# Router counts and the second norm's product moved between engines in a fused attention and mixture-of-experts kernel

## The edit

The carried counts of G3, the difference of the two maxima and the counts of P3 are computed by GpSimd, each sum after a wait for the one before it. The second norm becomes four ScalarE passes (scale by the root) and one GpSimd product with g2, at a new step HG in head 3, position 6. In P2 two products become one and a sum and a maximum become one maximum; the one-hot of the chosen expert moves from P3 to the end of P2. The places of all other steps are unchanged. The diff, without the changed waits on TensorE:

```diff
+    put(3, 6, ("HG", -1, 0))
...
 # gpsimd, body
+                    if kind == "G3":
+                        pool.wait_ge(s_top, at("top", "G2", rel, 0))
+                        if b + rel > 0:
+                            pool.wait_ge(s_share, b + rel)
+                        nc.gpsimd.tensor_tensor(tk[:, 0, :, 0], mx[:, 1, :], mx[:, 0, :], ALU.subtract).then_inc(s_dif, 1)
+                        nc.gpsimd.tensor_copy(ohc[:, 0], carry[:, :, :])
+                        link(nc.gpsimd.tensor_tensor(ohc[:, 1], carry[:, :, :], oh[:, 0], ALU.add))
+                        for n in range(2, NT):
+                            link(nc.gpsimd.tensor_tensor(ohc[:, n], ohc[:, n - 1], oh[:, n - 1], ALU.add))
+                        nc.gpsimd.tensor_tensor(carry[:, :, :], ohc[:, NT - 1], oh[:, NT - 1], ALU.add).then_inc(s_oh, 1)
+                        pool.wait_ge(s_oh, at("oh", "G3", rel, 0))
+                    if kind == "P3":
+                        pool.wait_ge(s_chosen, at("chosen", "P2", rel, 0))
+                        nc.gpsimd.tensor_copy(pickc[:, 0], pcarry[:, :])
+                        link(nc.gpsimd.tensor_tensor(pickc[:, 1], pcarry[:, :], pick[:, 0], ALU.add))
+                        for n in range(2, NT):
+                            link(nc.gpsimd.tensor_tensor(pickc[:, n], pickc[:, n - 1], pick[:, n - 1], ALU.add))
+                        nc.gpsimd.tensor_tensor(pcarry[:, :], pickc[:, NT - 1], pick[:, NT - 1], ALU.add).then_inc(s_pick, 1)
+                        pool.wait_ge(s_pick, at("pick", "P3", rel, 0))
+                    if kind == "HG":
+                        pool.wait_ge(s_scaled, at("scaled", "H1R", rel, 0))
+                        nc.gpsimd.tensor_tensor(xf, xf, row("g2").unsqueeze(1).to_broadcast([P, NT, D]), ALU.mult).then_inc(s_xf, 1)
...
 # scalar, body
+                    elif kind == "H1R":
+                        if b + rel > 0:
+                            act.wait_ge(s_scat, 16 * NT * (b + rel))
+                        act.wait_ge(s_rstd, at("rstd", "H1S", rel, 0))
+                        for n in range(NT):
+                            last = nc.scalar.activation(xf[:, n, :], h1[:, n, :], ACT.Copy, scale=st[:, 7, n:n + 1])
+                        last.then_inc(s_scaled, 1)
...
 # vector, body
-                    elif kind == "H1R":
...
-                        for n in range(NT):
-                            last = v.scalar_tensor_tensor(xf[:, n, :], h1[:, n, :], st[:, 7, n:n + 1], row("g2"),
-                                                          ALU.mult, ALU.mult)
...
-                    elif kind == "G3":
-                        v.tensor_copy(ohc[:, 0], carry[:, :, :])
-                        link(v.tensor_tensor(ohc[:, 1], carry[:, :, :], oh[:, 0], ALU.add))
-                        for n in range(2, NT):
-                            link(v.tensor_tensor(ohc[:, n], ohc[:, n - 1], oh[:, n - 1], ALU.add))
...
-                        for k in range(2):
-                            last = v.tensor_tensor(emi[:, :, k, :], em[:, :, k, :], iota, ALU.mult)
-                        link(last)
-                        link(v.tensor_reduce(tk[:, 2], emi[:, :, :, :], AX.X, ALU.add))
-                        link(v.tensor_tensor(tk[:, 3, :, 0], tk[:, 2, :, 0], tk[:, 2, :, 1], ALU.max))
...
+                        link(v.tensor_tensor(emi[:, :, :, :].rearrange("p n k e -> p (n k) e"),
+                                             em[:, :, :, :].rearrange("p n k e -> p (n k) e"),
+                                             const("iota").unsqueeze(1).to_broadcast([P, NT * 2, E]), ALU.mult))
+                        link(v.tensor_reduce(tk[:, 3, :, 0], emi[:, :, :, :].rearrange("p n k e -> p n (k e)"), AX.X, ALU.max))
+                        v.tensor_tensor(pick[:, :, :], iota, tk[:, 3, :, 0:1].to_broadcast([P, NT, E]), ALU.is_equal)\
+                            .then_inc(s_chosen, 1)
```

More of the change, by code:

```diff
@@ L440, in attention_kernel @@
         s_xf = sem("s_xf")
+        s_scaled = sem("s_scaled")
         s_oh = sem("s_oh")
@@ L448, in attention_kernel @@
         s_chain = sem("s_chain")
+        s_route = sem("s_route")
+        s_chosen = sem("s_chosen")
         s_half = sem("s_half")
@@ L630, in _, with link @@
             pool_own = [(s_half, 3)]
+            routed = [0]
+            def link(ins):
+                routed[0] += 1
+                ins.then_inc(s_route, 1)
+                pool.wait_ge(s_route, routed[0])
             def body(b, which):
@@ L705, in body @@
                 pool_own[0] = own
+            pool.wait_ge(s_setup, 1)
             run_bodies(pool, body)
@@ L799, in body @@
                         if i == 0:
-                            when(pe, s_xf, at("xf", "H1R", rel - 1, 0))
+                            when(pe, s_var, at("var", "H1S", rel - 1, 0))
                         for qt in range(NT):
@@ L876, in body @@
                     elif kind == "XF":
-                        pe.wait_ge(s_xf, at("xf", "H1R", rel, 0))
+                        pe.wait_ge(s_xf, at("xf", "HG", rel, 0))
                         for n in range(NT):
@@ L1321, in body @@
                         own = mean_square(h1[:, :, :], step, EPS)
-                    elif kind == "H1R":
-                        if b + rel > 0:
-                            dve.wait_ge(s_scat, 16 * NT * (b + rel))
-                        dve.wait_ge(s_rstd, at("rstd", "H1S", rel, i))
-                        for n in range(NT):
-                            last = v.scalar_tensor_tensor(xf[:, n, :], h1[:, n, :], st[:, 7, n:n + 1], row("g2"),
-                                                          ALU.mult, ALU.mult)
-                        last.then_inc(s_xf, 1)
-                        own = (s_xf, at("xf", *step))
                     elif kind in ("Q", "K"):
@@ L1345, in body @@
                         filled(step)
+                        if b + rel > 0:
+                            dve.wait_ge(s_dif, b + rel)
                         emptied(v.tensor_tensor(lg[:, 0], bk[:, 0:NT * E].rearrange("p (n e) -> p n e", n=NT),
@@ L1355, in body @@
                             link(v.tensor_reduce(mi[:, :], eq[:, :, :], AX.X, ALU.min))
-                            link(v.tensor_tensor(oh[:, :, k, :], less, bcast(mi[:, :], E), ALU.is_equal))
+                            last = v.tensor_tensor(oh[:, :, k, :], less, bcast(mi[:, :], E), ALU.is_equal)
+                            if k == 1:
+                                last.then_inc(s_top, 1)
+                                own = (s_top, at("top", *step))
                             if k == 0:
+                                link(last)
                                 v.scalar_tensor_tensor(lg[:, 1], oh[:, :, 0, :], -3.0e38, lg[:, 0], ALU.mult,
@@ L1360, in body @@
                                 own = (s_top, at("top", *step))
-                    if kind == "G2":
-                        own = (s_chain, chained[0])
-                    elif kind == "G3":
-                        v.tensor_copy(ohc[:, 0], carry[:, :, :])
-                        link(v.tensor_tensor(ohc[:, 1], carry[:, :, :], oh[:, 0], ALU.add))
-                        for n in range(2, NT):
-                            link(v.tensor_tensor(ohc[:, n], ohc[:, n - 1], oh[:, n - 1], ALU.add))
-                        v.tensor_tensor(carry[:, :, :], ohc[:, NT - 1], oh[:, NT - 1], ALU.add).then_inc(s_oh, 1)
-                        v.tensor_tensor(tk[:, 0, :, 0], mx[:, 1, :], mx[:, 0, :], ALU.subtract).then_inc(s_dif, 1)
-                        own = (s_dif, at("dif", "DX", rel, 0))
                     if kind == "PC":
@@ L1384, in body @@
                         iota = const("iota").unsqueeze(1).to_broadcast([P, NT, E])
-                        for k in range(2):
-                            last = v.tensor_tensor(emi[:, :, k, :], em[:, :, k, :], iota, ALU.mult)
-                        link(last)
-                        link(v.tensor_reduce(tk[:, 2], emi[:, :, :, :], AX.X, ALU.add))
-                        link(v.tensor_tensor(tk[:, 3, :, 0], tk[:, 2, :, 0], tk[:, 2, :, 1], ALU.max))
[L1390 to L1399, removed]
+                        link(v.tensor_tensor(emi[:, :, :, :].rearrange("p n k e -> p (n k) e"),
[4 more added lines that the diff above has]
+                            .then_inc(s_chosen, 1)
+                        own = (s_chosen, at("chosen", *step))
                     elif kind == "RA":
```

## The program it belongs to

```python
xn = _layernorm(x, axis=-1)
x = x + attn_ref(xn, ...) + ffn_ref(xn, ...)
# in ffn_ref
h = x + _attention(_rmsnorm(x, g1), wq, wk, wv, wo)
return h + _moe(_rmsnorm(h, g2), router_w, router_b, w1, w2, w3)
# in _moe
vals, idx = jax.lax.top_k(logits, TOPK)
scores = jax.nn.softmax(vals, axis=-1)
cap = int(np.floor(n * CAP_FRAC))
oh = jax.nn.one_hot(idx, E, dtype=jnp.float32)
pos = jnp.cumsum(jnp.cumsum(oh, axis=0), axis=1).astype(jnp.int32)
emask = oh * (pos < cap)
tmask = jnp.sum(emask, axis=-1)
assign = jnp.einsum('tke,e->tk', emask, jnp.arange(E, dtype=jnp.float32)).astype(jnp.int32)
m = jnp.max(assign, axis=-1)
y = y_all[m, jnp.arange(n)]
slot = jnp.where(tmask[..., None] > 0, y[:, None, :], xf[:, None, :])
out = jnp.einsum('tkD,tk->tD', slot, scores)
```

## Where the time went without the edit

| | before |
|---|---|
| median time of 3 runs | 1093.89 us (1090.7 to 1105.36) |
| profiled execution, its time and span | 1097.44 us, 1095.6 us |
| PE, DVE, ACT, POOL busy | 893.5, 837.8, 620.9, 583.8 us |
| granted TensorE clock, mean | 0.933 |
| chain that ended last: PE, DVE, POOL | 35%, 18%, 8% of the span |
| a product of 128x512 on POOL (L651) | 1330 ns |

### Profiler output for the unedited kernel

How to read it: one execution, slowest core, us unless ns; L and a number is a source line. 1 busy time by engine, 2 the same in 40 slices (tenths; PEclk the granted TensorE clock), 3 DMA queues, 4 the chain that set the end, 5 groups by cost and what they waited for, 6 DMA issues and landing times.

```text
span 1095.6 us, 19747 instructions
## 1 busy us (share of the span) xinstructions
PE 893.5 (82%) x6130; PEld 666.3 (61%) x6130; DVE 837.8 (76%) x1978; ACT 620.9 (57%) x1759; POOL 583.8 (53%) x566
## 2 busy tenths in 40 slices
PE   2459879799889988899889998999899698942993
PEld 1347647666666666676667676667666576631662
DVE  3248857999789878998899789978898679743562
ACT  1237646576566656675668556756666556601550
POOL 1337664476536744575467547645675447421255
PEclk9579899999989999999989999999899899965997
DMA  4486655624373246424733473347334642222420
GB/s 151 114 233 194 184 173 136 153 49 98 102 162 75 71 108 161 96 69 102 179 77 88 96 182 79 84 100 166 92 76 99 154 101 59 86 69 73 109 83 28
DMA packets 67127, 123.58 MB, mean 113 GB/s; under 512 B 14210, under 2 KB 24708, under 8 KB 65744
## 3 DMA queue, kind: packets, MB, share of 16 engines
q1 hardware_dynamic: 59936, 87.32, 32.1%
q10 hardware_dynamic: 1152, 16.78, 7.0%
q0 software_dynamic: 5936, 18.22, 4.8%
HBM read 30.65 MB, written 20.83 MB: 47 GB/s over the span
## 4 chain that ended last, share of the span: by engine, by line
PE 35%; DVE 18%; SPq 13%; DMA 12%; issue 10%; POOL 8%; ACT 3%; POOLq 0%; DVEq 0%; ACTq 0%
DMA r_swap<-r_sin 6%; SPq L569 5%; PE bank L792 5%; PE bank L779 5%; PE bank L764 3%; PE bank L932 3%; DVE negm L1164 3%; PE bank L765 3%; PE bank L802 2%; POOL rot L651 2%; SPq L588 2%; PE bank L723 2%; DMA klo<-row_l 2%; DVE row_out L1327 2%; SPq L589 2%
## 5 line engine op out<-in xcount | busy, mean ns | idle before, releaser
L1007 ACT ACTIVATE p_area<-bank,negm 128x128 f32<-128x128 f32 (+3 forms) x512 | 270.5, 529 | 176.4 <-DVE negm L1164 174.1
L764 PE MATMUL bank<-kh,qs 128*128 128x128 f32 (+3 forms) x512 | 206.5, 403 | 98.7 <-ACT p_area L1007 41.4
L1164 DVE TENSOR_REDUCE negm<-bank 128x1 f32<-128x128 f32 (+3 forms) x512 | 237.3, 477 | 53.8 <-PE bank L766 51.8
L1019 ACT ACTIVATE pt<-bank 128x384 f32<-128x384 f32 (+1 forms) x384 | 201.9, 526 | 95.2 <-PE bank L779 93.8
L779 PE MATMUL bank<-c_all,p_area 128*128 128x128 f32 x1280 | 211.9, 282 | 2.0 <-ACT pt L1019 2.0
L764 PEld LDWEIGHTS bank<-kh,qs 128*128 128x128 f32 x512 | 101.1, 197 | 135.3 <-ACT p_area L1007 72.5
L651 POOL TENSOR_TENSOR rot<-rot,r_swap 128x512 f32<-128x512 f32 x80 | 106.4, 1330 | 140.9 <-DMA r_swap<-r_sin 139.3
L765 PE MATMUL bank<-klo,qs 128*128 128x128 f32 (+3 forms) x512 | 169.7, 331 | 0.0
L669 POOL COPY rden_q<-rden 128x256 f32<-128x256 f32 x128 | 59.0, 461 | 194.9 <-DVE rden L1169 193.1
L792 PE MATMUL bank<-pt,v 128*64 128x512 f32 (+3 forms) x1024 | 152.0, 439 | 1.3 <-ACT v L989 1.3
L779 PEld LDWEIGHTS bank<-c_all,p_area 128*128 128x128 f32 x1280 | 145.5, 146 | 9.8 <-ACT pt L1019 3.3
(11 more groups left out here) (212 smaller groups left out, 1633.4 us busy)
## 6 DMA issues: line engine op xcount, KB each, us to landing
r_swap<-r_sin SPq DMA_DIRECT2D x320, 64.0 KB, 2.0
qs<-row_h SPq DMA_DIRECT2D x128, 128.0 KB, 2.3
qs<-row_l SPq DMA_DIRECT2D x128, 128.0 KB, 2.4
lin_area<-v_rows ACTq DMA_DIRECT2D x8, 2048.0 KB, 13.5
sorted_rows<-empty_row POOLq DMA_DIRECT2D x15, 774.0 KB, 5.7
kh<-row_h SPq DMA_DIRECT2D x64, 128.0 KB, 2.4
klo<-row_l SPq DMA_DIRECT2D x64, 128.0 KB, 2.4
p_area<-sorted_rows SPq DMA_DIRECT2D x29, 129.0 KB, 2.1
```

Of the source, the lines that this page charges most:

```text
L764: nc.tensor.matmul(bk[:, 0:w], tile(qs[:, n % NQ, :], qt), kh[:, n // G, 0:w], start=True, stop=False)
L1007: nc.scalar.activation(prob[:, n % NH, QOFF[qt]:QOFF[qt] + w], score_bank[scored(b, rel, n, qt)][:, 0:w], ACT.Exp, bias=negm[:, n % NH, qt ...
L1019: nc.scalar.activation(pt[:, n % NH, POFF[js[0]]:POFF[js[0]] + w], turn_bank[(n * 3 + piece) % 2][:, 0:w], ACT.Copy).then_inc(s_p, 1)
L1164: v.tensor_reduce(negm[:, n % NH, qt:qt + 1], score_bank[scored(b, rel, n, qt)][:, 0:(qt + 1) * P], AX.X, ALU.max, negate=True).then_inc(s ...
```

## Expected

TensorE, busy 107.2 of 120 us, could win at most about 13 us per stretch, only where VectorE holds it up. Terms 20 + 3 - 5 - 2 gave 16 us less, 1078 us, range 1054 to 1095 us.

## On the chip

Run time went up by 2.2%.

The changed kernel takes 1120.52 us (three runs, 1120.38 to 1125.14) against 1093.89 us; the ratio is 1.022, with a 95% interval of 1.0119 to 1.032.

What follows compares the result with a forecast made beforehand.

Steps and rivals of the forecast that it cites:

- only 0.5 us a batch, 3 us in all: Second norm before TensorE's transposes: moving its passes to ScalarE and GpSimd gains 0.5 us a batch, 3 us in all.
- 20 us over seven batches: TensorE waits behind both counts and the joined expert numbers: about 2.9 us a batch saved, 20 us over seven batches.
- 5 us back: Added work, 1.2 us of ScalarE and some 4 us of GpSimd a batch, delays rotations and softmax copies: 5 us lost.
- The 1070 ns of each small sum: Counts on VectorE: their 128x16 sums take 1070 ns each when GpSimd is at work.
- The last batch's router, "2 us more": Router with nothing beside it: norm becomes ScalarE plus GpSimd and counts cross engines, costing 2 us more.
- The other side, "1100 us": GpSimd's sums and product delay rotated queries and transposes 2 us more a batch than VectorE gives; slower by over 2%: 0.08.

## Review

### Why the prediction was wrong

I had predicted 1078 us (1054 to 1095), within 2% of before or faster; the kernel took 1120.52 us, ratio 1.022 (1.0119 to 1.032).

The main cause of the loss is the place of the second norm's product in GpSimd's order. It stands behind the root of the next batch's normalisation, which waits for VectorE, which waits for an earlier GpSimd operation (the subtraction that gives the low half of a rotated query). TensorE, which needs the product for its transposes, was idle before them 26.7 us instead of 10.3 us over six batches. Moved ahead of that root, with nothing else changed, the loss is gone: 1093.02 us beside 1096.66 us of the kernel before, ratio 0.9961 (0.9932 to 0.999). With the norm put back on VectorE the kernel took 1094.18 us beside 1096.66 us, ratio 0.9963, so at the good place the norm's new path neither costs nor gains anything that these runs can show; with the norm alone changed, at the bad place, it took 1112.14 us, ratio 1.0128 (1.0086 to 1.0171).

Point by point:

- **The norm, "only 0.5 us a batch, 3 us in all" as a gain.** This step failed, and turned the sign: changed alone, the norm cost 1.3 per cent, about 14 us. I saw that TensorE would wait for ScalarE and then for a GpSimd product "in its own queue", but I priced it as if GpSimd took it up when ScalarE was done. What stands ahead of it there was in the list of steps: a root whose input VectorE computes one place earlier. In one batch of the trace ScalarE was done at 552.07 us, GpSimd was free at 553.23 us and began the product at 556.37 us.
- **The slower matmuls, which were in no term.** Over half of the loss is no idle time: TensorE's busy time rose by 14.4 us for the same 6130 matmuls, and idle time by 8.4 us. With the product moved earlier the busy time was 893.9 us, as before (893.5), so the slower matmuls went with the stall. What the granted clock did after it is told in the last section.
- **The counts and expert numbers, "20 us over seven batches", less "5 us back" for ScalarE and GpSimd.** VectorE was relieved of them, but with the norm back on VectorE the two changes together were worth only 0.4% (1094.18 beside 1096.66 us), where 20 less 5 us had been forecast. TensorE's waits before the score matmuls did shrink, from 50.4 to 46.6 us over six batches, but a wait of 4.5 us came up before the matmuls of the linear-attention branch that read r_a. The term that was mis-sized is the price on GpSimd, put at no more than 5 us. Leaving out four of the small operations of the first counts there gave 1.15 per cent of the time, about 12.6 us (ratio to before 0.9848 instead of 0.9963), and computing both chains twice cost 1.4 per cent, about 15 us (1.0103 instead of 0.9963). The sums push a 128x512 subtraction of GpSimd into VectorE's scan, where it took 2.19 us instead of 1.28, and VectorE's next rotation waits 0.8 us for it; doubled, they make it wait 2.05 to 2.64 us. Behind that rotation stands the new wait of TensorE before the matmuls that read r_a: 0.5 us over six batches without the four operations, 4.5 us with them, 10.7 us with both chains doubled. These waits are smaller than the times lost, and how the rest comes about was not shown; with the chains doubled it is slower matmuls (busy time 894.1 to 906.0 us) and no idle time.
- **The 1070 ns of each small sum.** The prediction took the counts from VectorE because their 128x16 sums took 1070 ns each there while GpSimd was at work. On GpSimd they took 222 ns each, so that part of the reading held. The Trainium skill, in Perfetto Trace Analysis, section Optimizing Scalar/DVE Operations, warns that moving work between GpSimd and VectorE "might not help", since they share a read port. The outcome agrees, 0.4% for the counts and the expert numbers together: the sums became shorter, and the subtraction behind them longer where it fell into VectorE's scan. That the port is the cause no run here shows.
- **The last batch's router, "2 us more".** The sign held, the size was short: from the start of the norm to the end it was 121.3 us before and 124.6 us after (1095.6 less 974.32; 1118.4 less 993.80), 3.3 us more. Of these, 1.4 us are the norm on two engines, and 1.9 us lie behind ScalarE's copy of the transposed norm (118.9 to 120.8 us).
- **The other side, "1100 us".** I named the right way, GpSimd's product and sums delaying TensorE's transposes, gave it 2 us a batch more than VectorE gives back, and a chance of 0.08 to being slower by over 2%. It took 2.7 us a batch at the transposes alone, and the slower matmuls came on top.

One thing stays open. The norm alone cost 1.3 per cent, yet taking it out of the changed kernel gave 2.6 (1.022 to 0.9963). The intervals of the two slower kernels, 1.0086 to 1.0171 and 1.0119 to 1.032, overlap, and the changed kernel was not timed again beside the later ones, so this may be noise between sessions; that the two parts make each other worse on GpSimd was not shown.

### What to carry to other kernels

When a step moves to another engine in a fixed order, its cost is not its duration but the moment at which that engine reaches it: look at what stands just ahead of it there, and what that waits for. Here three positions in the list were worth 2.6 per cent (ratio 1.022 against 0.9961). An engine that is busy 53% of the span, as GpSimd was before, can still be on the path at one spot: four small operations of 0.2 us each a batch cost about 12.6 us over eight batches. Leaving out or doubling the suspected work is a cheap test of it.

### What the runs showed of the hardware

The granted clock of TensorE was lower behind the longer stalls, and the matmuls' busy time grew by more (14.4 us) than the idle time (8.4 us). The table has the mean granted clock in seven stretches of 14 us, one in each batch that has heads beside the router. They start about 12 us after ScalarE's copy into xres, near the transposes of the second norm.

| batch | 1 | 2 | 3 | 4 | 5 | 6 | 7 |
|---|---|---|---|---|---|---|---|
| before | 1.00 | 0.83 | 0.88 | 0.76 | 1.00 | 0.89 | 1.00 |
| after | 0.88 | 0.71 | 0.63 | 0.76 | 0.76 | 0.76 | 0.82 |

In six of the seven the clock is lower after the change, and in the fourth it is the same. In four-microsecond steps around the fourth, the changed kernel shows what came first (length, busy us of PE, PEld, DVE, ACT and POOL with the count of instructions, granted clock, DMA share, GB/s):

```profile
549.70:553.70 4.00, 1.64 (x12) 1.11 (x10) 0.68 (x2) 4.00 (x14) 2.85 (x3) 1.00 0.00 0
553.70:557.70 4.00, 0.00 (x1) 0.04 (x1) 2.65 (x8) 1.27 (x4) 2.32 (x3) 0.82 0.69 164
557.70:561.70 4.00, 4.00 (x20) 4.00 (x21) 1.42 (x2) 2.21 (x6) 1.07 (x1) 0.50 0.52 123
```

TensorE was busy 1.64 us and then not at all in 8 us; the next 4 us, all busy, ran at 0.50, the lower of its two levels, 1.2 GHz. The Trainium skill, in TensorE: Matmul & The Clock Gate, section What's actually happening, has the same two levels, 1.2 and 2.4 GHz; this trace agrees, with 1.00 and 0.50 of full speed.

The kernel before falls to the same level in the same batch, behind 8 us in which TensorE was busy 3.71 us. Slow stretches were there already; the change made more of them, and in batches 1, 5 and 7 of the table there was none before:

```profile
545.00:549.00 4.00, 2.08 (x14) 1.48 (x13) 3.25 (x6) 3.68 (x10) 2.93 (x4) 1.00 0.19 45
549.00:553.00 4.00, 1.63 (x16) 1.50 (x16) 3.90 (x10) 2.70 (x8) 1.46 (x3) 0.99 0.49 114
553.00:557.00 4.00, 4.00 (x21) 3.91 (x21) 3.53 (x8) 1.65 (x6) 2.46 (x4) 0.50 0.57 137
```

GpSimd's 128x512 subtraction was stretched where it began during a scan of VectorE: 2.19 us against 1.28 us in the two batches shown. In the trace of the kernel before, the 12 of these subtractions that began during a scan took 2.17 to 2.22 us, and the other 68 took 1.26 to 1.34 us. Begun first, the subtraction kept its 1.28 us and the scan took 1.79 us instead of 1.61. The small sums of 128x16 took 1070 ns on average on VectorE (the median is 1198 ns; the shortest, in the last batch, where GpSimd was idle, took 174 ns) and 222 ns on GpSimd.
